# An attention projection in two row tiles with banks of their own, and the product with ones two steps earlier

### What is the reference?

```python
scores = jnp.einsum('bkgqd,bkld->bkgql', qg, k) / D_K ** 0.5
probs = jax.nn.softmax(scores, axis=-1)
ctx = jnp.einsum('bkgql,bkle->bkgqe', probs, v)
ctx = ctx.reshape(B, N_HEADS, L, D_V).transpose(0, 2, 1, 3).reshape(B, L, N_HEADS * D_V)
return ctx @ W_out + b_out          # and then x + this
```

### Which lines change?

A projection is made of half-height matmuls: the 64 rows of the even head and those of the odd head go to two banks (2 and 3), and VectorE adds the two banks to the rows in two instructions, the second waiting for the first. Each projection has twelve matmuls in place of six. Bank 3 is also the bank of the product with ones, so that product moves from the fifth step of a block (kt 4) to the third (kt 2), and the steps that follow from it move too: the inversion from 5 to 3, the division from 5 to 4, the high part of the context from 6 to 5. The low part stays at 6.

```diff
-            at_sum, at_inverse, at_divide, at_high, at_low = 4, 5, 5, 6, 6
+            at_sum, at_inverse, at_divide, at_high, at_low = 2, 3, 4, 5, 6
...
# scores_max(j), on TensorE
+                    if j > LEAD and (j - LEAD - 1) % TPB == at_sum:
+                        if (j - LEAD - 1) // TPB > 0:
+                            pe.wait_ge(b_log, (j - LEAD - 1) // TPB)
                     if j > LEAD and (j - LEAD - 1) % TPB in at_out:
                         n = j - LEAD - 1
                         if n // TPB > QUAD:
-                            pe.wait_ge(b_added, halves(n // TPB, at_out.index(n % TPB)))
-                        if n % TPB == at_sum and n // TPB > 0:
-                            pe.wait_ge(b_log, n // TPB)
+                            pe.wait_ge(b_added, 2 * halves(n // TPB, at_out.index(n % TPB)))
...
# sum_keys(pb)
                     pe.wait_ge(b_sum, (TPB - 1) * (pb + 1))
+                    if QUAD < pb + 1 < BLOCKS:
+                        pe.wait_ge(b_added, 2 * halves(pb + 1, 0))
...
# project(pb, part)
-                        pe.wait_ge(b_added, halves(pb, part) - 1)
-                    products(bank_out, pb, 2 * part, True, False)
-                    products(bank_out, pb, 2 * part + 1, False, True).then_inc(b_proj, 1)
+                        pe.wait_ge(b_added, 2 * (halves(pb, part) - 1))
+                    cols = slice(qt * P, (qt + 1) * P)
+                    for i in range(2):
+                        slot, pair = QUAD * (quad % 2) + 2 * part + i, pairs[2 * part + i]
+                        for m, (c, w) in enumerate(((ctx_h, wo_h), (ctx_h, wo_l), (ctx_l, wo_h))):
+                            for h in range(2):
+                                rows = slice(h * DV, (h + 1) * DV)
+                                mm = nc.tensor.matmul(ps[:, bank_out + h, 0:D], c[rows, slot, cols], w[rows, pair, :],
+                                                      start=(i == 0 and m == 0), stop=(i == 1 and m == 2))
+                    mm.then_inc(b_proj, 1)
...
# VectorE
                         dve.wait_ge(b_proj, halves(pb, at_out.index(kt)))
                         add_output(bank_out, pb)
+                        dve.wait_ge(b_added, 2 * halves(pb, at_out.index(kt)) - 1)
+                        add_output(bank_out + 1, pb)
```

More of the change, by code:

```diff
@@ L896, in project @@
                 def project(pb, part):
-                    quad = projection(pb)[0]
+                    quad, pairs, qt, _ = projection(pb)
                     if pb == QUAD + 1:
@@ L929, in _ @@
                 last = range(BLOCKS, BLOCKS + QUAD + 1)
+                pe.wait_ge(b_added, 2 * halves(BLOCKS - 1, 1))
                 sum_keys(BLOCKS - 1)
-                pe.wait_ge(b_added, halves(BLOCKS - 1, 1))
                 pe.wait_ge(b_exp2, 2 * UNITS)
@@ L1097, in _ @@
                     if pb == BLOCKS + QUAD:
-                        dve.wait_ge(b_added, halves(BLOCKS - 1, 1) + 1)
+                        dve.wait_ge(b_added, 2 * halves(BLOCKS - 1, 1) + 1)
                     add_output(bank_last[pb - BLOCKS], pb)
```

### What does the profiler show before the change?

One profiled execution on the slowest core, in us unless ns is written; L12 is line 12 of the kernel. 1 busy time (PEld: TensorE's weight loads), 2 busy tenths in 40 slices (PEclk: granted clock), 3 DMA queues, 4 the chain that ended last, 5 costly groups with the idle time before them and its releaser, 6 DMA issues. The chain is left out here.

```text
span 1248.7 us, 20206 instructions
## 1 busy us (share of the span) xinstructions
PE 1183.5 (95%) x5824; PEld 490.6 (39%) x5824; DVE 852.8 (68%) x1347; ACT 1002.5 (80%) x2099; POOL 819.0 (66%) x905
## 2 busy tenths in 40 slices
PE   6885688999999999999999999999999999999897
PEld 5653222333333333333333333333333333333565
DVE  5666655777777777777777777777777777773486
ACT  4544577999999999999999999999998999998342
POOL 5553388777777777777777777777777767778320
PEclk9997689999999999999999999999999999999998
DMA  5658111111111111111111112111111111200011
GB/s 166 200 161 236 52 27 48 49 49 49 49 49 49 49 49 48 49 48 47 47 47 48 47 46 48 48 49 49 49 49 49 49 49 49 49 3 2 17 60 60
DMA packets 64727, 74.53 MB, mean 60 GB/s; under 512 B 25729, under 2 KB 39794, under 8 KB 64626
## 3 DMA queue, kind: packets, MB, share of 16 engines
q1 hardware_dynamic: 64066, 72.54, 21.3%
q10 hardware_dynamic: 560, 0.79, 0.2%
HBM read 53.36 MB, written 19.92 MB: 59 GB/s over the span
## 5 line engine op out<-in xcount | busy, mean ns | idle before, releaser
L1047 DVE TENSOR_REDUCE negm<-ps 128x1 f32<-128x1024 f32 x512 | 625.8, 1223 | 273.1 <-PE ps L839 273.1
L1008 ACT ACTIVATE probs<-ps 128x512 f32<-128x512 f32 x1024 | 557.4, 599 | 102.0 <-PE ps L854 90.3
L763 POOL TENSOR_TENSOR key_sums<-key_sums,probs 128x512 f32<-128x512 f32 x384 | 491.1, 1279 | 215.0 <-ACT probs L1008 205.1
L868 PE MATMUL ps<-probs,vg 128*64 128x512 f32 x2048 | 556.1, 621 | 1.0 <-ACT probs L1008 0.8
L958 ACT ACTIVATE ps<-ps,negm 128x1024 f32<-128x1024 f32 x256 | 278.7, 1089 | 19.4 <-DVE negm L1047 19.4
L839 PE MATMUL ps<-k,q 48*128 48x512 f32 x1024 | 259.1, 506 | 24.1 <-ACT ps L958 18.4
L839 PEld LDWEIGHTS ps<-k,q 48*128 48x128 f32 x1024 | 97.1, 188 | 435.0 <-issue 301.6
L854 PE MATMUL ps<-q,k 50*128 50x512 f32 x1024 | 208.4, 403 | 7.9 <-DMA q<-shift_rows 6.0
L868 PEld LDWEIGHTS ps<-probs,vg 128*64 128x64 f32 x2048 | 102.2, 135 | 160.7 <-ACT probs L1008 95.1
L760 POOL TENSOR_TENSOR key_sums<-probs 128x512 f32<-128x512 f32 x64 | 81.8, 1278 | 57.0 <-ACT probs L1008 57.0
L854 PEld LDWEIGHTS ps<-q,k 50*128 50x128 f32 x1024 | 97.8, 187 | 27.2 <-ACT probs L1008 14.9
(11 more groups left out here) (86 smaller groups left out, 885.5 us busy)
## 6 DMA issues: line engine op xcount, KB each, us to landing
q<-qk_parts SPq DMA_DIRECT2D x384, 64.0 KB, 2.6
qk_parts<-parts_t SPq DMA_DIRECT2D x16, 512.0 KB, 4.0
k<-qk_parts SPq DMA_DIRECT2D x64, 128.0 KB
vg<-v_rows SPq DMA_DIRECT2D x32, 256.0 KB, 8.2
xs<-in_L_attn_x_dram SPq DMA_DIRECT2D x8, 512.0 KB, 5.4
v_rows<-v_out SPq DMA_DIRECT2D x8, 512.0 KB, 5.4
k<-qk_parts SPq DMA_DIRECT2D x64, 64.0 KB
q<-shift_rows SPq DMA_DIRECT2D x256, 2.0 KB
```

The lines of the kernel that those rows point to most:

```text
L763: nc.gpsimd.tensor_tensor(total, total, new, ALU.add).then_inc(b_sum, 1)
L868: mm = nc.tensor.matmul(ps[h * DV:(h + 1) * DV, bank_ctx, :], vg[pb // 2 % KRING][:, kt, :], probs[:, n % RING, h, :], start=(kt == 0), st ...
L1008: nc.scalar.activation(probs[:, n % RING, h, :], ps[:, bank_scores(n, h), :], ACT.Exp).then_inc(b_exp2, 1)
L1047: nc.vector.tensor_reduce(negm[:, pb % 4, j % TPB:j % TPB + 1], ps[:, bank:bank + 2, :], AX.XY, ALU.max, negate=True).then_inc(b_max, 1)
```

### What were the times without the change?

| | before |
|---|---|
| median of 3 runs | 1250.31 us (1247.42 to 1252.75) |
| the profiled execution | 1250.61 us, its span 1248.7 us |
| PE busy | 1183.5 us (95%) |
| DVE busy | 852.8 us (68%) |
| ACT busy | 1002.5 us (80%) |
| POOL busy | 819.0 us (66%) |
| busy in the 100 us from 600 on | PE 100.00, DVE 70.49, ACT 90.51, POOL 70.57 us |

### What happened to the run time?

New time over old: 1.0521, so slower.

The changed kernel takes 1314.81 us (median of 4 runs, 1311.33 to 1317.97) against 1249.21 for the kernel before (4 runs): a ratio of 1.0521, with a 95% interval of 1.0483 to 1.0559. It is 65.6 us slower. The profiled execution has a span of 1311.5 us against 1248.7.

A forecast was written before the change was run, and what follows sets the result against it. TensorE was taken to bound the kernel; savings from row tiles, the second add's waits and the logarithm stall summed to 16.04 us a block against 15.79, 15 us over 59 blocks, giving 1265 us, between 1246 and 1284.

The forecast's parts named there:

- TensorE bounds the kernel, and six pairs of half-height products cost what six whole ones do: Projection steps: TensorE busy without a gap in the steady stretch; paired row-tile products overlap entirely, 0.70 us a projection against 0.90.
- The second add keeps TensorE from collecting what the row tiles save: Projection steps: a dependent 0.42 us VectorE add delays the next scores, making kt 0 2.76 us and kt 4 2.62.
- The step after the product with ones waits about 0.13 us for the logarithm, and the product adds 0.45: After the product with ones: logarithm ends at 1.54 us, TensorE ready at 1.46; with the signal, about 0.13 us stall.
- A block is 6 x 1.68 us plus the two projection steps, the product and its stall: Steady block: 6 x 1.68 + 2.76 + 2.62 + 0.45 + 0.13 = 16.04 us against 15.79; 15 us over 59 blocks.
- The opposite way: Projection steps: second add ends before TensorE needs it, block 15.3 us, kernel near 1221 us; faster by over 0.5%: 0.13.

### Why was the prediction wrong?

The time was forecast at 1265 us, between 1246 and 1284, with 0.67 for slower. It came out slower, at 1314.8 us, far outside the range. (A block of the attention has eight steps of key tiles, kt 0 to 7; each of 59 blocks has a projection in kt 0 and in kt 4.) The main cause of the measured loss is that TensorE waits in two places, for two engines. The one that costs more when taken back alone is ScalarE's wait for GpSimd: ScalarE, which runs its instructions in program order, stands 0.81 us in each block for a division on GpSimd, with the exponentials that TensorE needs behind it. With the high part of the context copied in kt 6 instead of kt 5 and all else as changed, the kernel took 1278.1 us, 36.7 less, and with only the division and the key sum exchanged on GpSimd, all work and all steps as changed, it took 1278.3. The other is the second add on VectorE: without it the kernel took 1290.5 us with the copy in kt 5, and 1236.1 with the copy in kt 6, where the add costs 42.0 us. With both taken back the kernel is 1.1% faster than before, but it leaves the odd heads' half of each projection out of the output.

The direction was forecast for a reason that holds, but that reason gives only part of the loss: without ScalarE's wait the complete kernel takes 1278.1 us, 2.3% more than before and inside the forecast range.

- *TensorE bounds the kernel, and six pairs of half-height products cost what six whole ones do.* Right. The pairs start 0.12 us apart, as the single products did (636.48 and 636.60). The estimate of 0.70 for a projection was 0.02 to 0.04 us short: without the second add and with the copy late a projection step takes 2.40 to 2.42 us, where a plain one takes 1.68, against 2.57 before. The Trainium skill, "TensorEngine Tiling (Array Packing)", section "Tiling Modes", says that a change of tiling mode drains TensorE while tiles of one mode work independently. By that rule, the traces agree: the first product of a projection follows the scores after 0.23 us in row tiles (636.25 to 636.48) and 0.32 over all rows (608.48 to 608.80).
- *The second add keeps TensorE from collecting what the row tiles save.* Right, and this was the reason given for a slower kernel. The sizes were a little short: kt 0 came to 2.87 us against 2.76 forecast, kt 4 to 2.69 against 2.62. In kt 0 the adds ended where expected, 2.71 us after the step began (0.86 us for the two); what was missing is the way from their end to the next scores, 0.16 us (638.62 to 638.78) instead of the 0.04 taken. In kt 4 it is 0.14 us (630.26 to 630.40). The kernel's use of the banks says why TensorE must wait at all: banks 2 and 3 are also those of the odd scores, so a projection borrows them between one odd tile's maximum and the next odd tile's scores, and a second add in series lengthens the loan. The Trainium skill, "TensorEngine Tiling (Array Packing)", section "Performance Considerations", warns that tiling speeds up TensorE but not the evacuation of PSUM; the 42.0 us of the second add against the 21.1 us that row tiles with one add gained are this case's number.
- *The step after the product with ones waits about 0.13 us for the logarithm, and the product adds 0.45.* Right in kind, a little short in size: the wait is 0.18 us and the product about 0.5, so that kt 2 lasts 2.35 us where the sum had 2.26. With the product with ones, the inversion and the division moved as in the change, but the old projection and the copy in kt 6, the kernel took 1257.2 us, 8.7 more than before.
- *A block is 6 x 1.68 us plus the two projection steps, the product and its stall.* This step failed, and it is the one that put the time outside the range. It held the five steps without a projection or product, and kt 5 and 6 among them, at their old 1.68 us. It gave no reason for that: it named ScalarE only with its average, 91% busy, and where it follows the logarithm, and GpSimd not at all, and it put the moved division and copy at nothing. It never followed them through their queues. In the kernel before, the division stood in kt 5 and the copy in kt 6, a whole step apart; the change moved the copy to 5 and the division to 4, and GpSimd reaches the division of kt 4 only behind that step's key sum. ScalarE then waits 0.81 us with TensorE's next exponentials behind it in its queue. kt 5 and 6 came to 1.86 and 1.98 us. The early blocks, which have no projection, were put at nothing as well; there the loss was larger, 18.64 us a block against 17.73 with the copy in kt 6, and 4 us in all against the kernel before by the first projection. The whole size of this error, without row tiles: with the steps moved but the old projection, the kernel took 1301.1 us with the copy in kt 5 and 1257.2 with it in kt 6, 43.9 less, of which the steady block (16.50 against 15.91 us) explains 0.59 x 59 = 35, and the early blocks 7.5 (the first projection step starts at 234.42 against 226.90).
- The opposite way, that the second add would end before TensorE needs it and the kernel land near 1221 us, did not come about: in the trace after, TensorE waits 0.41 and 0.20 us for the adds in each block. Even with the second add left out and the copy late, the kernel took 1236.1 us.

The sum of the misses in a block: 0.18 + 0.30 for kt 5 and 6, 0.11 + 0.07 for the two adds, 0.09 for kt 2 and its product make 0.75; 16.04 forecast and 16.76 measured differ by 0.72.

Two waits of a block do not add up. The second add costs 24.3 us when ScalarE's wait is there and 42.0 when it is not. What TensorE loses at the add in kt 4 gives ScalarE time before kt 5: with the add left out, kt 5 grows from 1.86 to 2.15 us.

### What carries over to other kernels?

When work moves to another step, follow each moved instruction through the queue of its engine: what must it wait for there, and what stands behind it that the bounding engine needs. An average of 9% idle time on ScalarE and 29% on GpSimd did not tell of a wait of 0.81 us at one point of each block. Where several waits may overlap, take each back alone and both together: the gain of one is only what the next wait leaves of it. And where a faster form of product needs a second bank, count the time for which the banks are held, not the products alone.

### What did the runs show of the hardware?

Twice as many matmuls and weight loads, at half the height, cost TensorE no issue time here: twelve of each went through at 0.12 us a pair, each pair's two weight loads overlapping entirely. The rows of the kernel after (columns: start, length, engine, line, operation; x2 counts two loads, one for each row tile, that together take 0.19 us):
```profile
636.48 0.19 PEld L916 LDWEIGHTS ps<-wo_l,ctx_h 64*128 64x128 f32 x2
...
636.60 0.19 PEld L916 LDWEIGHTS ps<-wo_h,ctx_l 64*128 64x128 f32 x2
```
The page gives their mean as 185 to 186 ns, so the two of a pair lie on top of each other. The granted clock has no part in the result, at its upper level (2.4 GHz) through the steady stretch in both kernels: 0.978 in the kernel before and 0.977 after over the whole span, and 1.00 from 500 to 900 us in both.
